# A graph network whose indirect gathers skip the lanes outside a step's nodes

### What does this kernel compute?

```python
h = jnp.maximum(_layernorm(x, axis=-1), 0.0)
x = x + segment_sum(h[src], dst)                              # sum
h = jnp.maximum(_layernorm(x, axis=-1), 0.0)
x = x + rgcn(h, ...)                                          # rel0, rel1, each:
#   m = relu(h[src] + edge_attr); mean of m per (etype, dst); einsum with weight; + h @ root + bias; batch norm
...
x = x + gcn(h, ...)                                           # gcn: segment_sum((h @ W)[src] * norm, dst), layer norm
h = jnp.maximum(_layernorm(x, axis=-1), 0.0)
x = x + conv(relu(conv(h, ...)), ...)                         # att0, att1, each:
#   alpha = segment_softmax(q[dst] . k[src] / sqrt(ch), dst); segment_sum(v[src] * alpha, dst)
```

### Which lines change?

Each lane's place relative to the step's block is compared with 0 and with the block's width. A lane outside gets 65536 added to its source index, above the table's last row (3199), and each indirect gather is given the bound 3199 and told to leave out indices above it. The rows of such lanes are then not written, so the rings are cleared once at the start. For list1 the plain destination, without the edge type, is needed too: TensorE picks it with four more products in each of two halves, into a sixth bank.

```diff
@@ -47,6 +47,7 @@
 assert 2 * CA <= 512
 SEG = R * WB
 FAR = 1.0e6
+OUTSIDE = 65536.0
 BIG = 2.0 ** 100
 EPS = 1e-5
 RW_MAX = 137
@@ -135,7 +136,7 @@
         hit = arena[:, o:o + NCH * SB].rearrange("p (c s) -> p c s", c=NCH); o += NCH * SB
         spread = arena[:, o:o + 2 * NCH * P].rearrange("p (a c f) -> p a c f", a=2, c=NCH); o += 2 * NCH * P
         tri = arena[:, o:o + P]; o += P
-        tmp_s = arena[:, o:o + 3 * SB].rearrange("p (a s) -> p a s", a=3); o += 3 * SB
+        tmp_s = arena[:, o:o + 5 * SB].rearrange("p (a s) -> p a s", a=5); o += 5 * SB
         tc = arena[:, o:o + 9 * NCH].rearrange("p (a c) -> p a c", a=9); o += 9 * NCH
         tci = arena[:, o:o + 2 * NCH].bitcast(I32).rearrange("p (a c) -> p a c", a=2); o += 2 * NCH
         couple_i = arena[:, o:o + 6 * NCCH * P].bitcast(I32).rearrange("p (a c f) -> p a c f", a=3, c=NCCH); o += 6 * NCCH * P
@@ -402,7 +403,8 @@
                         s = par * H8 + k
                         nc.gpsimd.indirect_dma_start(
                             out=ring[:, s, :], out_offset=None, in_=table,
-                            in_offset=bass.IndirectOffsetOnAxis(ap=idx[:, par, k:k + 1], axis=0)).then_inc(gath[s], 16)
+                            in_offset=bass.IndirectOffsetOnAxis(ap=idx[:, par, k:k + 1], axis=0),
+                            bounds_check=NP - 1, oob_is_err=False).then_inc(gath[s], 16)
                 halves(pool, halves_of[ph], half)
 
 
@@ -615,9 +617,9 @@
                 for hf in range(2):
                     if hf:
                         pe.wait_ge(ev(nm + ".read"), at(nm + ".read", hf))
-                    for q in range(5):
+                    for q in range(6):
                         for c in range(NCH):
-                            lhs = (spread[:, 0, c, :], ones[:, :], row_key[:, c, :], row_f[:, 1, c, :], spread[:, 1, c, :])[q]
+                            lhs = (spread[:, 0, c, :], ones[:, :], row_key[:, c, :], row_f[:, 1, c, :], spread[:, 1, c, :], row_f[:, 0, c, :])[q]
                             last = nc.tensor.matmul(bank[1 + q][:, 0:hw], lhs, hit[:, c, hf * hw:(hf + 1) * hw],
                                                     start=(c == 0), stop=(c == NCH - 1))
                     last.then_inc(ev(nm + ".picked"), 1)
@@ -757,6 +759,7 @@
             v.memset(locA[:, SA:SA + H8], FAR).then_inc(dve_done, own.up())
             v.memset(srcA[:, SA:SA + 2 * H8], 0).then_inc(dve_done, own.up())
             v.memset(blkA[:, CA:CA + H4], 0).then_inc(dve_done, own.up())
+            v.memset(rings[:, :], 0.0).then_inc(dve_done, own.up())
             dve.wait_ge(ev("iotas"), at("iotas", 4))
             v.tensor_scalar(ident[:, :], iota[:, 0:P], iota_p[:, :], None, ALU.is_equal).then_inc(dve_done, own.up())
             v.tensor_scalar(tri, iota[:, 0:P], iota_p[:, :], None, ALU.is_gt).then_inc(dve_done, own.up())
@@ -824,13 +827,21 @@
                     v.tensor_scalar(c, valid, -FAR, FAR, ALU.mult, ALU.add).then_inc(dve_done, own.up())
                     dve.wait_ge(dve_done, own.count())
                     v.tensor_tensor(b, bank[1][:, 0:cols], a, ALU.add).then_inc(dve_done, own.up())
-                    v.tensor_copy(srcA[:, 0:SA].rearrange("p (g u) -> p g u", u=2), by_couple(bank[3])).then_inc(dve_done, own.up())
                     dve.wait_ge(dve_done, own.count())
                     v.tensor_copy(blkA[:, 0:CA], b).then_inc(dve_done, own.up())
                     v.scalar_tensor_tensor(a, b, -float(width), c, ALU.mult, ALU.add).then_inc(dve_done, own.up())
                     dve.wait_ge(dve_done, own.count())
                     v.tensor_tensor(locA[:, 0:SA].rearrange("p (g u) -> p g u", u=2), by_couple(bank[2]),
                                     a.rearrange("p (g u) -> p g u", u=1).broadcast_to([P, cols, 2]), ALU.add).then_inc(dve_done, own.up())
+                    dve.wait_ge(dve_done, own.count())
+                    below, above = tmp_s[:, 1, 0:SA], tmp_s[:, 2, 0:SA]
+                    v.tensor_scalar(below, locA[:, 0:SA], 0.0, None, ALU.is_lt).then_inc(dve_done, own.up())
+                    v.tensor_scalar(above, locA[:, 0:SA], float(width), None, ALU.is_ge).then_inc(dve_done, own.up())
+                    dve.wait_ge(dve_done, own.count())
+                    v.tensor_tensor(below, below, above, ALU.add).then_inc(dve_done, own.up())
+                    dve.wait_ge(dve_done, own.count())
+                    v.scalar_tensor_tensor(srcA[:, 0:SA].rearrange("p (g u) -> p g u", u=2), below.rearrange("p (g u) -> p g u", u=2), OUTSIDE,
+                                           by_couple(bank[3]), ALU.mult, ALU.add).then_inc(dve_done, own.up())
                     dve.wait_ge(dve_done, own.count())
                     dve.sem_inc(ev(nm + ".made"), 1)
                     for u in range(2):
@@ -849,9 +860,17 @@
                     v.tensor_scalar(c, bank[2][:, 0:hw], -FAR, FAR, ALU.mult, ALU.add).then_inc(dve_done, own.up())
                     dve.wait_ge(dve_done, own.count())
                     v.tensor_tensor(b, bank[1][:, 0:hw], a, ALU.add).then_inc(dve_done, own.up())
+                    below, above = tmp_s[:, 3, 0:hw], tmp_s[:, 4, 0:hw]
+                    v.tensor_tensor(above, bank[6][:, 0:hw], c, ALU.add).then_inc(dve_done, own.up())
+                    dve.wait_ge(dve_done, own.count())
                     v.tensor_tensor(c, bank[3][:, 0:hw], c, ALU.add).then_inc(dve_done, own.up())
-                    v.tensor_copy(srcB[:, w], bank[4][:, 0:hw]).then_inc(dve_done, own.up())
-                    dve.wait_ge(dve_done, own.count())
+                    v.scalar_tensor_tensor(above, b, -float(width), above, ALU.mult, ALU.add).then_inc(dve_done, own.up())
+                    dve.wait_ge(dve_done, own.count())
+                    v.tensor_scalar(below, above, 0.0, None, ALU.is_lt).then_inc(dve_done, own.up())
+                    dve.wait_ge(dve_done, own.count())
+                    v.scalar_tensor_tensor(above, above, float(width), below, ALU.is_ge, ALU.add).then_inc(dve_done, own.up())
+                    dve.wait_ge(dve_done, own.count())
+                    v.scalar_tensor_tensor(srcB[:, w], above, OUTSIDE, bank[4][:, 0:hw], ALU.mult, ALU.add).then_inc(dve_done, own.up())
                     v.tensor_copy(blkB[:, w], b).then_inc(dve_done, own.up())
                     v.scalar_tensor_tensor(locB[:, w], b, -float(width), c, ALU.mult, ALU.add).then_inc(dve_done, own.up())
                     v.tensor_copy(tileB[:, w], bank[5][:, 0:hw]).then_inc(dve_done, own.up())
```

### Where does the old version spend its time?

The page is one execution under the profiler, slowest core; times in us unless marked ns, Lnnn a source line. Parts: engine busy times, 40 slices in busy tenths (PEclk is TensorE's granted clock), DMA queues, the critical chain, the costliest instruction groups (busy, mean ns, idle before and its releaser), DMA issues.

```text
span 4502.6 us, 73107 instructions
## 1 busy us (share of the span) xinstructions
PE 3067.1 (68%) x12255; PEld 2075.0 (46%) x12256; DVE 2921.8 (65%) x8899; ACT 982.5 (22%) x3628; POOL 2834.8 (63%) x2906
## 2 busy tenths in 40 slices
PE   5888866777785577777636666537667765766675
PEld 5777753333335233333524444316555553555553
DVE  5222237777778677777862222268888886888787
ACT  0000002222223222222310000014444442222222
POOL 3777776777771577777017777716666652666664
PEclk7555556666659666666855555568988887888888
DMA  2221114333340333333112112113333322333332
GB/s 68 52 52 52 52 40 112 104 105 104 105 92 0 100 105 104 104 104 104 6 28 52 52 52 53 49 52 88 90 89 91 90 76 72 89 88 89 87 89 75
DMA packets 288760, 339.79 MB, mean 75 GB/s; under 512 B 63778, under 2 KB 226780, under 8 KB 288732
## 3 DMA queue, kind: packets, MB, share of 16 engines
q0 software_dynamic: 107520, 250.80, 20.6%
q1 hardware_dynamic: 181212, 88.70, 6.9%
HBM read 324.53 MB, written 14.71 MB: 75 GB/s over the span
## 4 chain that ended last, share of the span: by engine, by line
POOL 32%; issue 22%; PE 15%; DVE 13%; DMA 11%; ACT 4%; DVEq 2%; POOLq 1%; ACTq 0%; SPq 0%
POOL rings L403 32%; DMA rings<-h_table,idx 7%; PE bank L636 5%; DMA rings<-kv_table,idx 3%; PE bank L735 3%; ACT arena L530 2%; DVE Y L994 1%; PE bank L677 1%; PE bank L651 1%; DVE arena L1153 1%; PE bank L579 1%; DVE arena L903 1%; PE bank L705 1%; DVE rings L1116 1%; PE bank L698 1%
## 5 line engine op out<-in xcount | busy, mean ns | idle before, releaser
L403 POOL DMA_INDIRECT rings<-h_table,idx x1968 | 1865.3, 948 | 903.6 <-issue 802.4
L403 POOL DMA_INDIRECT rings<-kv_table,idx x928 | 930.6, 1003 | 614.6 <-issue 348.2
L636 PE MATMUL bank<-rings 128*128 128x256 f32 x2080 | 1022.6, 613 | 361.5 <-ACT rings L456 202.4
L903 DVE TENSOR_TENSOR arena<-bank,arena 128x256 f32 (+2 forms) x1504 | 577.2, 384 | 986.5 <-PE bank L579 437.3
L579 PE MATMUL bank<-rings 128*128 128x128 f32 x1856 | 722.8, 494 | 319.7 <-DMA rings<-h_table,idx 267.0
L636 PEld LDWEIGHTS bank<-rings 128*128 128x128 f32 x2080 | 469.2, 274 | 913.9 <-DVE arena L903 702.6
L579 PEld LDWEIGHTS bank<-rings 128*128 128x128 f32 x1856 | 468.0, 313 | 517.4 <-DMA rings<-h_table,idx 376.3
L456 ACT ACTIVATE rings<-rings 128x128 f32<-128x128 f32 x1040 | 321.1, 309 | 823.4 <-DVE rings L976 816.1
L976 DVE TENSOR_TENSOR rings<-rings 128x128 f32<-128x128 f32 x1040 | 306.4, 295 | 216.7 <-DMA rings<-h_table,idx 206.3
L705 PE MATMUL bank<-arena,rings 128*128 x1888 | 308.0, 313 | 151.6 <-ACT rings L517 151.6
L735 PE MATMUL bank<-arena,rings 128*128 128x137 f32 (+1 forms) x1856 | 318.6, 339 | 115.5 <-DVE arena L1153 63.4
(11 more groups left out here) (186 smaller groups left out, 2919.0 us busy)
## 6 DMA issues: line engine op xcount, KB each, us to landing
rings<-in_edge_attr SPq DMA_DIRECT2D x1040, 64.0 KB, 1.9
rings<-h_table,idx POOLq DMA_INDIRECT x1968
rings<-kv_table,idx POOLq DMA_INDIRECT x928
kv_table<-arena SPq DMA_DIRECT2D x2, 3200.0 KB, 11.1
h_table<-H SPq DMA_DIRECT2D x3, 1600.0 KB, 7.3
h_table<-arena SPq DMA_DIRECT2D x1, 1600.0 KB, 7.1
out<-X SPq DMA_DIRECT2D x1, 1536.0 KB, 6.9
wrel<-in_L_gnn_weight SPq DMA_DIRECT2D x2, 512.0 KB, 5.5
```

The lines of the kernel that those rows point to most:

```text
L403: nc.gpsimd.indirect_dma_start(out=ring[:, s, :], out_offset=None, in_=table, in_offset=bass.IndirectOffsetOnAxis(ap=idx[:, par, k:k + 1], ...
L636: nc.tensor.matmul(bank[k][:, 0:SEG], ring_xe[:, s, :], ring_oh2[:, s, :], start=True, stop=True)\
L903: v.tensor_tensor(a, bank[(per * par + k) % 8][:, 0:width], a, ALU.add).then_inc(ev(ph + ".added"), 1)
```

### How fast was the old version?

| what | value |
|---|---|
| time, median of 3 runs | 4507.54 us (4505.87 to 4515.43) |
| span of the profiled execution | 4502.6 us |
| TensorE, matmul busy | 3067.1 us (68%) |
| VectorE busy | 2921.8 us (65%) |
| GpSimd busy | 2834.8 us (63%) |
| ScalarE busy | 982.5 us (22%) |
| queue of the indirect gathers, share of the 16 DMA engines | 20.6% |
| TensorE's mean granted clock | 0.693 of full speed |

### What happened to the run time?

Run time went up by 3.6%.

The changed kernel took 4667.89 us (median of 4 runs, 4666.02 to 4669.91), the kernel before 4506.70 us beside it: a ratio of 1.0355 (95% interval 1.0329 to 1.0381), 161 us slower. The profiled executions span 4667.4 and 4502.6 us, 164.8 us apart.

The account below looks back on a forecast made before the run. The prediction took GpSimd's issue of gathers, one every 1.25 us, as the bound. It added 16 us of preparation and 25 us of compare to 4507, making 4548, shaded to 4535 us, 8 times in 10 between 4340 and 4680.

Parts of the forecast that it names:

- The side: Whole kernel: slower by over 0.2%, chance 0.57, against 0.33 for faster and 0.10 for within 0.2%.
- GpSimd sets the pace and bytes do not: Where the change acts, GpSimd's issue of gathers is the bound, about 3600 of 4502.6 us; fewer rows are worth nothing.
- GpSimd handles a skipped index like any other: In each gather GpSimd still reads and handles every index, skipped or not, so skipping saves it little.
- The other side that was named: In the gathers, GpSimd's time falls with lanes left out: 391 us, some two thirds reaching the end; about 4260 us; faster 0.33.
- The compare at 0.01 to 0.02 us per gather: In every gather, the compare costs a little per lane: 0.01 to 0.02 us per gather, 30 to 60 us.
- Half of it on the chain: Of the compare's 30 to 60 us in the gathers, about half lies on the chain: 25 us.
- The preparation at 16 us: Ahead of the first products of sum, clearing, more products and VectorE's new operations add 16 us, on the path.
- Clearing the rings: In the preparation, clearing 8192 columns, priced at the 2.89 us of 3400, costs 7.0 us.
- The eight more products: In the preparation, eight more products of 0.44 us cost 3.5 us.
- VectorE's new operations: In the preparation, about ten operations of 0.42 us on list1 and some 2 us on list0, 6 us in all.
- The shading of 13 us for earlier landings: Whole kernel: the sum of 4548 us was shaded to 4535 for somewhat earlier landings of shorter gathers.

### Why the prediction missed by a factor of six

The kernel was forecast to become 27 us slower (4535 us; 25 us from the compare in the gathers, 16 from the preparation, less a shading) and became 161 us slower. The side and the range of 4340 to 4680 us held; the size did not.

**Main cause, shown.** Giving an indirect gather a bound makes it occupy GpSimd for 0.053 us longer (median 0.997 against 0.944 us), on each of 2896 gathers, whether any index is above the bound or not. With the bound alone put on the kernel before, nothing skipped and nothing else changed, the time rose by 154.5 us (ratio 1.0347), nearly all of the full change's loss (1.0355). In sum, rel0, rel1 and gcn GpSimd's issue of gathers sets the pace, so there the time follows it one to one: busy for 137.6 us more, these phases lasted 143.8 us longer, 6 of them for the longer preparation. The 202 us more that GpSimd is busy are 153 us of the bound itself and 49 us of gathers held up by VectorE, of which more below.

**GpSimd sets the pace and bytes do not: right.** The prediction read it from the even steps of 1.25 us, 0.94 busy and 0.30 of issue, and from the gathers' queue filling only 20.6% of the DMA engines. With nearly every lane skipped, 250.80 MB became 1.72 MB and the step in sum stayed at the 1.30 us that the bound alone gives. The Trainium skill says what this duration is (Perfetto Trace Analysis, DMA Instruction — SWDGE (GPSIMD)): the profiled end of such a DMA is when the descriptors are generated, not when the data have moved. The trace agrees: 1.00 us with 250.80 MB moved and with 1.72.

**GpSimd handles a skipped index like any other: right.** An undisturbed gather was as long with no lane skipped as with nearly all (0.997 us), and the queue's packets were the same 107520 in every kernel. The other side that was named, that GpSimd's time falls with the lanes left out, down to about 4260 us, would have needed gathers far under 0.94 us; there were none.

**The compare at 0.01 to 0.02 us per gather: this step failed.** The forecast let the compare with the bound cost a little per lane. That was guessed and no row priced it; the measured term is 0.053 us, about three to five times as much, and it didn't change with the lanes skipped. It was the factor that is multiplied by 2896, and 0.053 x 2896 is 153 us, where 30 to 60 were forecast.

**Half of it on the chain: too low.** Of the gathers' longer busy time the forecast let half reach the end, after the chain's 54% for GpSimd and issue. A chain's share was no such factor here. Outside the preparation, 164.8 - 15.3 = 149.5 us of 202 us more busy reached the end, three quarters. In the four phases with h_table all of it did, in attention 21 of 64 us.

**A term that was left out: collisions in gcn.** gcn became 45.4 us longer, where 464 x 0.053 = 24.6 us were due. The rest is 139 gathers of 1.02 to 1.25 us, 20.9 us in sum over 0.997 us each. The forecast had no term for them. The timeline of the kernel after shows how they arise:

```profile
2602.48 1.00 POOL L404 DMA_INDIRECT rings<-h_table,idx  x1 [0.30 <-issue]
...
2603.67 0.42 DVE L932 TENSOR_TENSOR rings<-iota,locA 128x256 f32<-128x256 f32 x1
...
2603.78 1.18 POOL L404 DMA_INDIRECT rings<-h_table,idx  x1 [0.31 <-ACT idx L422]
...
2605.27 0.99 POOL L404 DMA_INDIRECT rings<-h_table,idx  x1 [0.30 <-issue]
```

VectorE's comparison began at 2603.67 and ran to 2604.09; the gather that started at 2603.78, with 0.31 us of it still to come, took 1.18 us. Over gcn the same holds: the 49 gathers that started with about 0.2 us of such a comparison still to run took 1.07 us on average, the 62 with about 0.3 us took 1.18, the 27 with about 0.4 us took 1.23, and the 249 that started with VectorE doing nothing took 1.00. The 31 gathers that started within 0.05 us of the comparison's own start weren't held up: they took 1.00 us, and the comparison up to 0.50. Before the change the timeline has the comparison starting just after the gather, and the gather is not held up:

```profile
2504.04 0.94 POOL L403 DMA_INDIRECT rings<-h_table,idx  x1 [0.30 <-issue]
2504.06 0.44 DVE L913 TENSOR_TENSOR rings<-iota,locA 128x256 f32<-128x256 f32 x1
```

In gcn of the kernel before, 213 gathers started while a VectorE instruction with one of its two inputs in PSUM (L903) still ran, and they took 0.94 us, too. With the bound alone gcn lasted 626.3 us with 164 gathers held up; with nearly every lane skipped it lasted 602.9 us, which is close to 464 x 1.30: the comparisons started 0.7 to 0.9 us into a gather and none of the gathers took more than 1.01 us. With the preparation of the lists and rings alone, without any bound, 27 gathers of gcn were held up, for 4.4 us in all. So these 20 us hang on when the comparison falls against the gather's start. That is read from traces; no kernel was made that moves the comparison alone. In rel0 and rel1 gathers that start under a VectorE instruction are lengthened too, by 13 us more in all than before the change, and in attention by 15 us more.

The Trainium skill has a rule that bears on this (SBUF — State Buffer, Who interferes with whom): a VectorE instruction with two inputs in SBUF contends with a GpSimd instruction that reads SBUF, and the order of issue decides which of them is blocked. The comparison has two such inputs and the gather reads its indices. The trace agrees where the comparison comes first: the gather waits. The other way round it shows little of a block: a comparison that began within 0.05 us of a gather's start took up to 0.50 us, one that began later within a gather 0.43 us, as between gathers.

**The preparation at 16 us: right.** The 17th gather, the first that waits for list1's products, came 15.3 us later with the preparation alone, without a bound and with nothing skipped (101.94 us against 86.62), and that kernel was slower by 22.8 us, interval 14 to 32. Clearing the rings was priced at 7.0 us from a smaller one and took 6.9. The eight more products were priced as eight instructions of 0.44 us, 3.5 us; each product is two instructions (64 for 32 products), and the sixteen more kept TensorE busy for 3.9 us. VectorE's new operations were priced at 6 us and took 4.6.

**The shading of 13 us for earlier landings: not resolved.** The full change and the same kernel with nothing skipped have ratios of 1.0355 and 1.0372 with overlapping intervals. Even with nearly every row left out the gain was 96 us, under 2.1%, and some 40 us of it are gathers that were no longer held up.

**Open:** what GpSimd does with the bound in its 0.053 us. The issue part of 0.30 us didn't move; what happens inside the gather no trace shows. The limit (`bounds_check`) and the word that an index above it is no error (`oob_is_err=False`) were always given together, so the runs don't tell which of the two costs.

### What carries over to other kernels?

Where GpSimd's issue of indirect gathers paces a stage, count gathers and not rows or bytes: here skipping a tenth to a fifth of the lanes saved nothing that could be resolved, and the bound that makes skipping possible cost 0.053 us on every gather and, with the gathers that came to be held up, 3.5% of the kernel. An option on an instruction that runs thousands of times on the pacing engine needs a price from a run; put it alone on the kernel before building anything around it. A guess multiplied by 2896 is where this forecast went wrong.

### What did the runs show of the hardware that was not expected?

- A skipped row keeps its place in the queue with 4 bytes: 107520 packets in every kernel, with 250.80, 217.99 and 1.72 MB. With nearly all lanes skipped the DMA engines' share fell to 1.6% but not to nothing.
- An undisturbed gather's time on GpSimd depended neither on the lanes skipped nor on the bytes: the bound cost 0.053 us per gather in sum, within two thousandths, at 0, 11 and nearly 100 lanes of 100 skipped.
- A comparison of 0.42 us with two inputs in SBUF holds up a gather that starts more than 0.05 us into it, by up to 0.25 us, and holds up none that started first. With the step of 1.30 us instead of 1.25, gcn went from 3 such gathers to 139 of 464, and this added 21 us to the 25 us of the bound itself; with nearly every lane skipped, at the same 1.30 us, there were none.
